# Attention and feed-forward block: the absolute values' transposes one iteration later, stages in new orders, ternary passes spread

## The edit

The transposes of the absolute values and the top-8 passes on them get a lag of 6 instead of 5, so the pipeline has one more iteration at its end. ScalarE does `absolute` last in its iteration instead of after `hT_affine`; TensorE does `abs_transpose` after `x_transpose`; VectorE does `largest` before `h_moments`. The two sums of the weights' absolute values go from ScalarE to VectorE, after the `negate_mean` of iteration 2. On GpSimd the six ternary passes, so far in iterations 3, 4, 5 and 6 at the end of the iteration, lie one by one in iterations 3, 4, 5, 6, 7 and 16, each right after `scales_of`. In iteration 0, x's mean is negated before the bias and mask terms are made. The near search (`search_h_near`) goes from the end of iteration 18 to behind `h_norm` in iteration 19.

```diff
--- before.py
+++ after.py
@@ -69,8 +69,7 @@
 PROBED2 = (NG // 2, NG - 1)
 MOST2 = 2040.0
 
-X_STATS, PROJECT, SOFTMAX, ATTEND, H_NORM, H_FEATURES = range(6)
-LARGEST = H_FEATURES
+X_STATS, PROJECT, SOFTMAX, ATTEND, H_NORM, H_FEATURES, LARGEST = range(7)
 VAR_X, VAR_H = E * LN_EPS, E * LN_EPS * LN_EPS / (1.0 + LN_EPS)
 G_SCALE = math.sqrt(E / (1.0 + LN_EPS))
 SPLIT_ROWS = (0, 32, 64)
@@ -431,11 +430,11 @@
                 pool.tensor_scalar(neg_half[:, :], gamma[:, :], -0.5, 0.0, ALU.mult, ALU.add).then_inc(halves, 1)
                 pool.wait_ge(halves, 2)
 
-            def ternary_sides(n):
-                w = (w1_nat, w2_nat)[n]
-                low, high = w_low[:, n * HID:(n + 1) * HID], w_high[:, n * HID:(n + 1) * HID]
-                pool.tensor_scalar(low, w, neg_half[:, n:n + 1], 1.0, ALU.is_lt, ALU.mult).then_inc(w_sides_ready, 1)
-                pool.tensor_scalar(high, w, half[:, n:n + 1], 1.0, ALU.is_gt, ALU.mult).then_inc(w_sides_ready, 1)
+            def ternary_below(n):
+                pool.tensor_scalar(w_low[:, n * HID:(n + 1) * HID], (w1_nat, w2_nat)[n], neg_half[:, n:n + 1], 1.0, ALU.is_lt, ALU.mult).then_inc(w_sides_ready, 1)
+
+            def ternary_above(n):
+                pool.tensor_scalar(w_high[:, n * HID:(n + 1) * HID], (w1_nat, w2_nat)[n], half[:, n:n + 1], 1.0, ALU.is_gt, ALU.mult).then_inc(w_sides_ready, 1)
 
             def ternary(n):
                 low, high = w_low[:, n * HID:(n + 1) * HID], w_high[:, n * HID:(n + 1) * HID]
@@ -447,25 +446,27 @@
                     x_variance(i, r)
                 if runs(i) or runs(i - H_NORM):
                     scales_of(i, r)
+                if isinstance(i, int) and i == 3:
+                    ternary_bounds()
+                    ternary_below(0)
+                if isinstance(i, int) and i == 4:
+                    ternary_above(0)
+                if isinstance(i, int) and i == 5:
+                    ternary(0)
+                if isinstance(i, int) and i == 6:
+                    ternary_below(1)
+                if isinstance(i, int) and i == 7:
+                    ternary_above(1)
+                if isinstance(i, int) and i == NG:
+                    ternary(1)
                 if runs(i - ATTEND):
                     h_variance(i - ATTEND, (r + ATTEND) % 2)
                 if runs(i - LARGEST):
                     keep_candidates(i - LARGEST, (r + LARGEST) % 2)
-                if not isinstance(i, int):
-                    return
-                if i == 2:
+                if isinstance(i, int) and i == 2:
                     pool.wait_ge(vec_in, 32)
                     pool.tensor_scalar(g_col[:, :], g_in, G_SCALE, 0.0, ALU.mult, ALU.add).then_inc(g_ready, 1)
                     search_tables()
-                if i == 3:
-                    ternary_bounds()
-                    ternary_sides(0)
-                if i == 4:
-                    ternary(0)
-                if i == 5:
-                    ternary_sides(1)
-                if i == 6:
-                    ternary(1)
 
             pipeline(pool, phase_a)
 
@@ -513,12 +514,6 @@
                     act.activation(dst[:, :], bank[n][:, 0:dst.shape[1]], ACT.Copy).then_inc(w_ready, 1)
                 act.wait_ge(w_ready, 3)
 
-            def weight_means():
-                act.wait_ge(ffn_in, 32)
-                for n, w in enumerate((w1_nat, w2_nat)):
-                    act.activation(spread[:, 0:HID], w[:, :], ACT.Abs, accum_out=w_sums[:, n:n + 1]).then_inc(w_abs, 1)
-                    act.wait_ge(w_abs, n + 1)
-
             def ctxT_copy(g, r):
                 act.wait_ge(ctxT_full, g + 1)
                 wait(act, v_full, g - 1)
@@ -574,12 +569,10 @@
                 act.activation(w12T[:, :], TR1.bitcast(BF16), ACT.Copy).then_inc(ffnT_out, 1)
 
             def phase_a(i, r):
-                for stage, lag in ((ctxT_copy, PROJECT), (exps, SOFTMAX), (hT_affine, H_FEATURES), (absolute, H_FEATURES), (xT_copy, PROJECT),
-                                   (k_copy, PROJECT), (pT_copy, SOFTMAX), (x_norm, X_STATS), (v_copy, PROJECT)):
+                for stage, lag in ((ctxT_copy, PROJECT), (exps, SOFTMAX), (hT_affine, H_FEATURES), (xT_copy, PROJECT), (k_copy, PROJECT),
+                                   (pT_copy, SOFTMAX), (x_norm, X_STATS), (v_copy, PROJECT), (absolute, H_FEATURES)):
                     if runs(i - lag):
                         stage(i - lag, (r + lag) % 2)
-                    if isinstance(i, int) and i == 2 and stage is k_copy:
-                        weight_means()
                 if isinstance(i, int) and i == NG + 2:
                     ternary_copies()
 
@@ -725,6 +718,11 @@
                 for j in range(G):
                     last = dve.max(dst[:, j * TOP:(j + 1) * TOP], abs_ps[:, j * T:(j + 1) * T])
                 last.then_inc(cand1_ready if is_last else top1_ready, 1)
+
+            def weight_sums():
+                dve.wait_ge(ffn_in, 32)
+                for n, w in enumerate((w1_nat, w2_nat)):
+                    dve.tensor_reduce(w_sums[:, n:n + 1], w[:, :], AXIS_X, ALU.add, apply_absolute_value=True).then_inc(w_abs, 1)
 
             def gammas():
 
@@ -901,24 +899,26 @@
 
             def phase_a(i, r):
                 for stage, lag in ((x_moments, X_STATS), (largest_score, SOFTMAX), (centre, SOFTMAX), (invert_sums, ATTEND), (residual, ATTEND),
-                                   (negate_mean, X_STATS), (h_norm, H_NORM), (h_moments, ATTEND), (largest, LARGEST)):
+                                   (negate_mean, X_STATS), (h_norm, H_NORM), (largest, LARGEST), (h_moments, ATTEND)):
                     if runs(i - lag):
                         stage(i - lag, (r + lag) % 2)
                     if not isinstance(i, int):
                         continue
-                    if i == 0 and stage is x_moments:
+                    if i == 0 and stage is negate_mean:
                         value_bias()
                         mask_terms()
+                    if i == 2 and stage is negate_mean:
+                        weight_sums()
                     if i == 3 and stage is centre:
                         gammas()
-                    if i == NG and stage is largest:
+                    if i == NG and stage is h_moments:
                         dve.wait_ge(tables, 11)
                         dve.wait_ge(cand1_ready, PROBED1[0])
                         first_probe(Q1, step1, 0, cand1, PROBED1[0], rank_h)
-                    if i == NG + 1 and stage is largest:
+                    if i == NG + 1 and stage is h_moments:
                         dve.wait_ge(cand1_ready, PROBED1[1])
                         second_probe(Q1, step1, 0, cand1, PROBED1[1], rank_h, MARGIN1)
-                    if i == NG + 2 and stage is largest:
+                    if i == NG + 3 and stage is h_norm:
                         search_h_near(Q1, step1)
 
             rank_h, step1 = order_statistics(TOK * E)[0], Chain(dve, Q1["step"])
@@ -1190,8 +1190,8 @@
                 last.then_inc(ffnT_full, 1)
 
             def phase_a(i, r):
-                for stage, lag in ((ctx_transpose, PROJECT), (attend, ATTEND), (h_transpose, H_FEATURES), (x_transpose, PROJECT), (k_project, PROJECT),
-                                   (p_transpose, SOFTMAX), (v_project, PROJECT), (abs_transpose, H_FEATURES), (score, PROJECT)):
+                for stage, lag in ((ctx_transpose, PROJECT), (attend, ATTEND), (h_transpose, H_FEATURES), (x_transpose, PROJECT), (abs_transpose, LARGEST),
+                                   (k_project, PROJECT), (p_transpose, SOFTMAX), (v_project, PROJECT), (score, PROJECT)):
                     if runs(i - lag):
                         stage(i - lag, (r + lag) % 2)
                     if stage is h_transpose and isinstance(i, int) and i == NG + 2:
```

## The computation

```python
def layernorm(x):                     # over the last axis of 128
    return (x - mean(x)) / sqrt(var(x) + 1e-5)

x = x + cross_attention(layernorm(x), ctx, mask, Wq, bq, Wk, bk, Wv, bv)   # x: 64 x 128 x 128, ctx: 64 x 77 x 128, one head
h = layernorm(layernorm(x)) * ln_g + ln_b
h = qlinear(h, w1)                    # w1: 512 x 128
out = x + qlinear(gelu(h), w2)        # w2: 128 x 512

def qlinear(x, w):
    amax = quantile(abs(x), 0.995)    # one value for the whole tensor
    s = 127 / amax
    xq = clip(round(x * s), -128, 127) / s
    gamma = mean(abs(w)) + 1e-5
    wq = clip(round(w / gamma), -1, 1) * gamma
    return xq @ wq.T
```

## Where the time went without the edit

| what | before |
|---|---|
| time, median of 3 | 242.8 us |
| profiled execution: own time, span | 241.52 us, 239.7 us |
| mean granted TensorE clock | 0.867 |
| busy PE, DVE, ACT, POOL | 169.2, 194.6, 173.1, 69.0 us |

### One profiled run, no edit

The page is one execution under the profiler, slowest core; times in us unless marked ns, Lnnn a source line. Parts: engine busy times, 40 slices in busy tenths (PEclk is TensorE's granted clock), DMA queues, the critical chain, the costliest instruction groups (busy, mean ns, idle before and its releaser), DMA issues.

```text
span 239.7 us, 4800 instructions
## 1 busy us (share of the span) xinstructions
PE 169.2 (71%) x1237; PEld 125.3 (52%) x1237; DVE 194.6 (81%) x691; ACT 173.1 (72%) x280; POOL 69.0 (29%) x141
## 2 busy tenths in 40 slices
PE   7199979789999999997544348777778401087672
PEld 7187968668888888886423212111112101085562
DVE  1535668489989898988967879999999998769993
ACT  3369958677999999995541039999999652299990
POOL 4152765653333333322310021444443000000000
PEclk9779999979999999999855559999999955559997
DMA  4833331112222200000000000000000000014574
GB/s 110 233 88 103 88 95 44 56 44 73 71 70 70 70 26 26 0 4 0 0 0 0 1 0 0 4 0 0 0 0 0 0 0 0 1 44 142 167 207 143
DMA packets 23982, 11.88 MB, mean 50 GB/s; under 512 B 1504, under 2 KB 23840, under 8 KB 23968
## 3 DMA queue, kind: packets, MB, share of 16 engines
q1 hardware_dynamic: 23968, 11.71, 17.0%
HBM read 7.52 MB, written 4.19 MB: 49 GB/s over the span
## 4 chain that ended last, share of the span: by engine, by line
DVE 38%; PE 21%; ACT 19%; issue 9%; POOL 7%; ACTq 2%; DMA 1%; SPq 1%; DVEq 0%; POOLq 0%
DVE top L1000 15%; DVE junk L737 6%; ACT u_all L631 5%; ACT junk L631 5%; ACT h L563 4%; PE ps L1141 3%; PE ps L1110 3%; DVE h L716 2%; PE ps L1152 2%; POOL h L405 2%; PE ps L1131 2%; ACT h L537 2%; PE ps L1160 2%; DVE h L726 2%; POOL h L437 2%
## 5 line engine op out<-in xcount | busy, mean ns | idle before, releaser
L1000 DVE MAX8 top<-ps 128x8 f16<-128x172 f32 (+1 forms) x180 | 43.9, 323 | 0.1
L607 ACT ACTIVATE h<-ps,deq 128x1024 f32 (+1 forms) x32 | 34.6, 1165 | 2.0 <-PE ps L1263 2.0
L563 ACT ACTIVATE h<-x_sb,h 128x127 f32<-128x127 f32 (+1 forms) x64 | 26.2, 485 | 7.1 <-DVE h L684 7.1
L405 POOL TENSOR_TENSOR h<-h,minus_half 128x8 f32<-128x8 f32 (+1 forms) x20 | 27.8, 1389 | 2.0 <-POOL h L392 0.3
L674 DVE BATCH_NORM_STATS2 h<-x_sb 128x6 f32<-128x256 f32 (+1 forms) x64 | 23.9, 418 | 4.4 <-DMA x_sb<-in_x 4.4
L1285 PE MATMUL ps<-w12T,h2q 128*128 128x128 bf16 x256 | 19.4, 239 | 9.9 <-DVE h2q L1056 9.8
L1256 PE MATMUL ps<-w12T,hq 128*128 128x512 bf16 x64 | 20.1, 397 | 8.0 <-DVE top L1000 4.8
L1263 PE MATMUL ps<-hq,w12T 128*128 128x512 bf16 x64 | 19.9, 395 | 6.1 <-ACT h L607 5.7
L1285 PEld LDWEIGHTS ps<-w12T,h2q 128*128 128x128 bf16 x256 | 16.9, 108 | 12.3 <-DVE h2q L1056 5.9
L592 ACT ACTIVATE u_all<-h,round_up,s_quant 128x512 f32 (+1 forms) x15 | 12.5, 847 | 13.4 <-DVE s_quant L977 13.4
L726 DVE MAX8 h<-ps 128x8 f32<-128x128 f32 x64 | 14.2, 284 | 6.6 <-PE ps L1126 6.6
(11 more groups left out here) (193 smaller groups left out, 383.5 us busy)
## 6 DMA issues: line engine op xcount, KB each, us to landing
x_sb<-in_x SPq DMA_DIRECT2D x16, 256.0 KB, 2.9
out_x<-x_sb SPq DMA_DIRECT2D x16, 256.0 KB, 2.3
h<-in_ctx SPq DMA_DIRECT2D x16, 154.0 KB
h<-in_L_ffn_w SPq DMA_DIRECT2D x2, 256.0 KB, 4.4
h<-in_L_xattn_Wk SPq DMA_DIRECT2D x1, 64.0 KB, 2.7
h<-in_L_xattn_Wv SPq DMA_DIRECT2D x1, 64.0 KB, 2.6
h<-in_L_xattn_Wq SPq DMA_DIRECT2D x1, 64.0 KB, 2.7
h<-in_L_xattn_bv SPq DMA_DIRECT2D x1, 64.0 KB, 3.4
```

Source lines behind the costliest of these rows:

```text
L405: pool.tensor_tensor(rstd[r][:, cols], var[r][:, cols], minus_half[:, cols], ALU.pow).then_inc(rstd_ready, 1)
L563: last = act.activation(x_hat[r][:, j * E:j * E + E - 1], group(x_sb, g, j, 1)[:, 0:E - 1], ACT.Identity, scale=rstd[r][:, j:j + 1], bias= ...
L607: act.activation(h2[:, bass.ds(c * (KB * GT) + k * (2 * GT), 2 * GT)], ps[:, 4 + 2 * k:6 + 2 * k, :].rearrange("p a b -> p (a b)"), ACT.Ge ...
L1000: last = dve.max(dst[:, at:at + TOP], ps[:, 2 * k:2 * k + 2, n:HID:SEG2])
```

## Expected

Only phase A's length counts, its steady iterations keeping TensorE, ScalarE and VectorE nearly full and its first ones lengthened by GpSimd's ternary passes. 242.8 - 5.0 (ramp) - 1.1 (steady) + 2.1 (end) = 238.8 us, range 235.3 to 241.6.

## Timing with the edit

New time over old: 0.949, so faster.

The changed kernel takes 230.43 us (median of 4 runs, 230.08 to 231.10) against 242.42 us before: 12.0 us less, ratio 0.949 with a 95% interval of 0.945 to 0.954.

A forecast was written before the change was run, and what follows sets the result against it.

The forecast's parts named there:

- the term of the end: End of phase A: with the near search moved before group 13's top 8, the last top 8 ends later, +2.1 us.
- TensorE is already fairly full there, so not all comes back: I take 5.0 us.: Ramp: VectorE's waits for the power, 6.7 us in all, should vanish, but only 5.0 us comes back.
- TensorE is nearly full, so I take 0.12 us for each of 9 iterations.: Steady state: h's transposes wait 0.32 us for v's copy, which now ends earlier; 1.1 us gained in all.
- Moving the weight sums [...]: zero.: Ramp: the move relieves ScalarE and puts about as much on VectorE where it has slack, so zero gain.
- The strongest way to the other side: TensorE's work bounds the ramp, only 2 us come back, and the end's extra iteration costs 4 us: 244.8 us.

## Looking back

### Why the prediction was wrong

The main cause of the 12.0 us is the place of GpSimd's ternary passes: with these six passes alone put back, the changed kernel took 237.4 us instead of 230.4, and with them alone changed, the kernel before took 236.6 us instead of 242.7. The passes stood in front of the power -1/2 of the variances, for which VectorE waits before it can negate x's mean. The forecast had the direction and this mechanism right and was 8.4 us too cautious (238.8 against 230.4): it sized two terms too small, left one out, and put one at nothing; only the term of the end held.

1. "TensorE is already fairly full there, so not all comes back: I take 5.0 us." This step failed in its size. The first full iterations of the pipeline gained 7.5 us (34.33 to 26.85 us from VectorE's residual of iteration 3 to that of iteration 8). The forecast counted three waits for the power, 6.7 us; a fourth, of 0.81 us in iteration 7, makes them 7.5 us. Then it took a quarter off on the strength of TensorE's busy share. How much of such waits comes back depended on the rest of the kernel. With the passes put back in the changed kernel, the waits were 7.15 us and the stretch was 7.14 us longer, so in sum nothing was hidden. With the passes alone changed in the kernel before, 7.5 us of waits went and 6.0 us came back. So a discount was right in kind there; the passes were still worth 1.0 us more than forecast, and the other 1.4 us came from parts for which the sum had nothing.

2. "TensorE is nearly full, so I take 0.12 us for each of 9 iterations." This step failed in its size too: the forecast had 1.1 us, the steady part gained 3.7. The iteration went from 5.95 to 5.49 us over eight of them. It was bound by a ring: ScalarE's copy of v frees a bank, TensorE transposes h into it, ScalarE takes the affine pass and, right behind it, the absolute values, then makes its copies, x's norm and the next copy of v. With the absolute values put back behind the affine pass and everything else as changed, the iteration was 5.96 us again and the kernel took 234.6 us, 4.2 more. The wait of 0.32 us in front of the transposes was only the visible tail of the ring; what left it was the absolute values' 0.63 us and waits of 0.2 to 0.3 us beside them. That only 0.46 us of this came back, because TensorE's own work binds next, is a reading of the rows and was not tried by a run. A better row to read for TensorE's room than its matmuls was its weight loads. In one iteration before (81.1 to 87.1 us) and one after (63.0 to 68.5 us):

```profile
81.10:87.10 6.00, 5.79 (x50) 5.29 (x49) 5.45 (x20) 5.61 (x13) 2.17 (x5) 1.00 0.24 73
```

```profile
63.00:68.50 5.50, 5.50 (x49) 5.24 (x48) 5.22 (x21) 5.36 (x13) 2.23 (x5) 1.00 0.26 75
```

The columns are the same as in the table of stretches: matmuls were busy 5.79 of 6.00 us, yet the same work went into 5.50 us. The weight loads were busy 5.29 of 6.00 and left 0.71 us, of which about 0.5 came back. The Trainium skill says the same on the page Perfetto Trace Analysis, section Identifying the Most-Contended Engine: matmul busy share is a poor measure of headroom, as matmuls are pipelined, and the share of weight loads is to be used beside the flops. This case's rows agree: the share of weight loads was 88% before (5.29 / 6.00) and 95% after (5.24 / 5.50).

3. The first negated mean had no term in the sum at all: the forecast passed over the one line that lets x's first norm begin before the bias and mask terms. It was worth 2.8 us: with those terms put back in front, the kernel took 233.2 us. ScalarE's first norm began at 7.23 us instead of 10.38 in the kernel before. Whether the clock has a share in this is open. Between 6.0 and 15.6 us the granted clock was 0.64 before, a mean over the two levels of 1.2 and 2.4 GHz, with TensorE idle for 4.6 us of that time; after the change it was 1.00. But with only the near search (a late part of the search for the quantile) put back in its old place, the granted clock was 0.50 from 10 to 12 us:

```profile
10.00:12.00 2.00, 2.00 (x9) 1.79 (x10) 0.85 (x3) 0.50 (x2) 0.98 (x2) 0.50 1.07 345
```

Iteration 3's residual still began at 19.92 us there, against 19.94 at the full clock. In the old order a longer stretch of the low clock goes with a later start: with the passes alone changed, which touches nothing before iteration 3, the clock was 0.50 from 14 to 18 us instead of 0.84, and that residual began at 24.21 us instead of 22.88.

"Moving the weight sums [...]: zero." This step failed as well: the move was worth 0.9 of the 1.4 us above. Iteration 4's residual began 5.54 us after iteration 3's in every trace with the sums on ScalarE and 4.67 to 4.68 us in every trace with them on VectorE, whatever else differed. No run moved the sums alone.

4. "By my order the last top 8 ends some 2 us later." This step held: the end of the stage took 2.2 us more. Most of it is the near search's new place. With the search put back at the end of iteration 18, the kernel took 228.7 us, 1.7 less than the changed one: the last h norm waits 0.7 us longer for it, but the third last top 8, behind which two more rounds of transpose and top 8 must follow one by one, comes 1.8 us earlier.

The undone parts add up: 7.0 + 4.2 + 2.8 - 1.7 = 12.3 us, against 12.0 measured. Executions of one kernel lie up to 2.5 us apart (241.38 to 243.90 us for the kernel before), so a match this close is partly luck. The weight sums' 0.9 us, the places of the other stages and the additional iteration make little together; none of them was tried alone, and effects that cancel remain possible. The change of ScalarE's order does not stand by itself either: made in the kernel before, without the lag of 6, it took 288.2 us, since TensorE then waited for the absolute values in front of the scores.

The strongest way to the other side had TensorE's own work bound the first iterations, with 2 us back, and the extra iteration cost 4 us. The first half is refuted by the 6.0 and 7.0 us; the second had the right sign and, at 2.2 us, about half the size, most of it from the near search and not from the iteration.

### What to carry to other kernels

Collect every wait of the chain before any discount, and take one off only iteration by iteration, for what would bind in its place: waits of this kind were worth 6.0 of 7.5 us in the kernel before and all of 7.1 us in the changed one. Judge TensorE's room by its weight loads rather than by its matmuls' busy share. A wait between two engines that returns in every iteration is the tail of a ring: add up the whole ring, and look for an operation in it that no one in the ring needs. Here it could leave only with a longer lag for its consumer; without that the kernel took 288.2 us. In the first iterations of a pipeline, and in its last ones, look for whatever stands in front of the first or last element of the chain: here one line at the start was worth 2.8 us and one line at the end 1.7 us.

### What the runs showed of the hardware

A wait can cost more than its length through TensorE's clock. With the absolute values last and the short lag, the engine idled 1.6 us in front of one iteration's transposes and 2.5 us in front of the next one's, and the granted clock was 1.00 and 0.57 to 0.59 in turn; 48 matmuls kept it busy 5.82 us in the one and 10.50 us in the other, and the iterations took 8.4 and 12.1 us. On its page TensorE: Matmul & The Clock Gate, section HAM oscillation, the Trainium skill describes a kernel whose clock falls again in every round of a loop, as TensorE waits for a DMA in each. This trace agrees in part: its waits are for ScalarE, and the clock falls in every second round.

The idle time just before a group of matmuls does not tell by itself at which level it runs. At the start of the kernel four transposes took 1.11 us after an idle time of 4.62 us and 0.66 us after one of 1.17 us, but also 1.11 us after one of 0.89 us, with the ternary passes put back. In this last trace the granted clock stands at 1.00 all the same, from 9 to 13 us, although the transposes took as long as elsewhere at the lower level. Why, no run here shows.
